# The combine at the end of a graph and expert kernel: VectorE's multiply-adds moved ahead of its additions, and the reads of the higher experts' results put on two queues

**Profile.** One profiled execution on the slowest core, in us unless ns is written; L12 is line 12 of the kernel. 1 busy time (PEld: TensorE's weight loads), 2 busy tenths in 40 slices (PEclk: granted clock), 3 DMA queues, 4 the chain that ended last, 5 costly groups with the idle time before them and its releaser, 6 DMA issues.

```text
span 1303.2 us, 27942 instructions
## 1 busy us (share of the span) xinstructions
PE 1185.4 (91%) x7835; PEld 825.8 (63%) x7835; DVE 726.9 (56%) x1533; ACT 401.6 (31%) x785; POOL 202.0 (15%) x245
## 2 busy tenths in 40 slices
PE   6798999999999999999999999988998578998990
PEld 3686776675666666666666666645665467877770
DVE  7888999983444344432543444324555756744455
ACT  1675656550000000000221111101111154565553
POOL 2000000000211211111000000000111154455540
PEclk8998999999999999999999999989999779999995
DMA  6111010014443344423431233211433121122257
GB/s 155 44 48 31 23 40 30 28 29 127 96 100 90 59 107 99 99 56 77 130 116 51 85 103 101 64 27 44 132 112 112 53 80 61 59 70 71 76 159 209
DMA packets 76318, 106.02 MB, mean 81 GB/s; under 512 B 12928, under 2 KB 61879, under 8 KB 76107
## 3 DMA queue, kind: packets, MB, share of 16 engines
q1 hardware_dynamic: 62500, 72.44, 18.6%
q0 software_dynamic: 11376, 25.55, 8.7%
q10 hardware_dynamic: 2356, 6.93, 2.1%
HBM read 76.99 MB, written 37.49 MB: 88 GB/s over the span
## 4 chain that ended last, share of the span: by engine, by line
PE 69%; DVE 12%; issue 9%; DMA 3%; DVEq 2%; POOL 2%; ACT 2%; ACTq 1%; another core or an unknown queue 0%; SPq 0%; POOLq 0%
PE ps L1921 41%; PE ps L1899 7%; PE ps L2084 5%; PE ps L2070 5%; PE ps L1867 4%; DVE v_b L1165 3%; PE ps L1972 2%; PE ps L1835 1%; POOL v_a L769 1%; DMA h_ring<-h_dram 1%; PE ps L2056 1%; DMA adj<-y_dram 1%; PE ps L1846 1%; DVE adj L1072 1%; DMA adj<-xs_dram,v_a 1%
## 5 line engine op out<-in xcount | busy, mean ns | idle before, releaser
L1921 PE MATMUL ps<-v_a,adj 125*125 125x512 f16 x1375 | 297.3, 379 | 0.0
L1921 PE MATMUL ps<-v_b,adj 125*125 125x512 f16 x1250 | 270.2, 379 | 1.4 <-DVE v_b L1190 1.4
L1921 PEld LDWEIGHTS ps<-v_a,adj 125*125 (+1 forms) x1375 | 187.6, 136 | 109.0
L1921 PEld LDWEIGHTS ps<-v_b,adj 125*125 x1250 | 170.6, 136 | 100.9 <-issue 1.9
L894 ACT ACTIVATE t_hi<-ps,cinv 125x256 f32<-125x256 f32 x125 | 59.1, 473 | 457.1 <-PE ps L1921 400.5
L1172 DVE SCALAR_TENSOR_TENSOR t_hi<-ps,cinv,t_hi 125x256 f32<-125x256 f32 x125 | 60.3, 482 | 238.4 <-ACT t_hi L894 238.4
L1165 DVE TENSOR_TENSOR v_b<-v_b 125x2560 f16<-125x2560 f16 x125 | 180.2, 1485 | 6.9 <-PE ps L1867 6.2
L1972 PE MATMUL ps<-v_b,adj 125*125 125x512 f16 x625 | 146.3, 394 | 6.4 <-DVEq L1358 3.0
L869 ACT ACTIVATE adj<-ps 125x625 f32 (+1 forms) x125 | 112.1, 905 | 66.6 <-PE ps L1867 65.7
L2084 PE MATMUL ps<-adj,v_b 128*128 x672 | 112.2, 274 | 14.5 <-issue 6.7
L1972 PEld LDWEIGHTS ps<-v_b,adj 125*125 125x125 f16 (+1 forms) x625 | 87.2, 142 | 58.1 <-issue 6.8
(11 more groups left out here) (285 smaller groups left out, 983.0 us busy)
## 6 DMA issues: line engine op xcount, KB each, us to landing
h_ring<-h_dram SPq DMA_DIRECT2D x125, 125.0 KB
v_a<-L_ffn_W SPq DMA_DIRECT2D x32, 256.0 KB, 3.3
v_b<-L_ffn_W SPq DMA_DIRECT2D x32, 256.0 KB, 3.4
adj<-w_dram SPq DMA_DIRECT2D x16, 512.0 KB, 5.1
w_dram<-w_hi SPq DMA_DIRECT2D x32, 128.0 KB, 1.9
hx_dram<-h_dram POOLq DMA_DIRECT2D x25, 125.0 KB, 2.3
hx_dram<-x POOLq DMA_DIRECT2D x25, 125.0 KB, 3.2
hx_dram<-L_gnn_b_out POOLq DMA_DIRECT2D x25, 125.0 KB, 4.1
```

The lines of the kernel that those rows point to most:

```text
L1921: last = te.matmul(ps[0:NP, u, :], of_tile(adj[0:NP, 0:ADJ], i, u, a * NP, NP), source[:, a, :], start=(a == 0), stop=(a == T - 1))
```

**Timings so far.**

| what | us |
|---|---|
| median of 3 runs | 1296.95 |
| lowest and highest | 1295.95, 1297.76 |
| the profiled execution's own time | 1305.29 |
| its span | 1303.2 |
| TensorE busy | 1185.4 (91%) |
| VectorE busy | 726.9 (56%) |
| ScalarE busy | 401.6 (31%) |
| GpSimd busy | 202.0 (15%) |

**Reference program.**

```python
x = x + gnn(layernorm(x), src, dst, ...)
# in the expert layer, for each node: two of eight experts
top_vals, top_idx = top_k(logits, 2)
w = softmax(top_vals)
y = y_e[top_idx[0]] * w[0] + y_e[top_idx[1]] * w[1]
out = x + y
```

**Patch.** VectorE does the multiply-adds of all five groups first, with one drain behind them, and then the five additions, each behind its wait for ScalarE. The reads of the higher results are split: groups 0, 2 and 4 stay on ScalarE's queue, groups 1 and 3 go to SyncE's, behind a wait there for all scatters, and ahead of the stores.

```diff
@@ SyncE
             for i in range(NB):
                 for part in HALVES:
                     sp.dma_start(y_in[i][0][part], y_v[0, part, i * WIN:(i + 1) * WIN, :]).then_inc(yc_in[0][i], 16)
+            for r in range(FR):
+                sp.wait_ge(y_out[r], 16 * (FT // FR))
+            for i in range(1, NB, 2):
+                for part in HALVES:
+                    sp.dma_start(y_in[i][1][part], y_v[1, part, i * WIN:(i + 1) * WIN, :]).then_inc(yc_in[1][i], 16)
             for i in range(NB):
                 sp.wait_ge(S["comb_ok"], i + 1)
                 for part in HALVES:
@@ ScalarE
             for r in range(FR):
                 act.wait_ge(y_out[r], 16 * (FT // FR))
-            for i in range(NB):
+            for i in range(0, NB, 2):
                 for part in HALVES:
                     act.dma_start(y_in[i][1][part], y_v[1, part, i * WIN:(i + 1) * WIN, :]).then_inc(yc_in[1][i], 16)
             for i in range(NB):
@@ VectorE
                 for t in range(WIN):
                     n = i * WIN + t
                     v.scalar_tensor_tensor(x1[:, n, :], y_in[i][0][:, t, :], w_top1[:, n:n + 1], x1[:, n, :], ALU.mult, ALU.add)
+            v.drain()
+            for i in range(NB):
                 dve.wait_ge(S["y2_ok"], i + 1)
-                v.drain()
                 group = x1[:, i * WIN:(i + 1) * WIN, :]
                 v.tensor_tensor(group, group, y_in[i][1], ALU.add).then_inc(S["comb_ok"], 1)
```

**Outcome.** About level: a run takes 0.16% less time than it did.

| kernel | median, us | lowest to highest | runs |
|---|---|---|---|
| before | 1295.12 | 1292.25 to 1297.76 | 22 |
| after | 1293.06 | 1289.34 to 1297.7 | 22 |

The ratio is 0.9984, with a 95% interval of 0.9976 to 0.9991: the change makes the kernel 2.1 us faster, with an interval of 1.2 to 3.1 us (0.9991 and 0.9976 of 1295.12).

A forecast was written before the change was run, and what follows sets the result against it. It took the serial combine to set the end: ScalarE done near 1295, addition near 1296.4, last store 4.4 us later at 1300.8, saving 2.4 us of 1303.2. It predicted 1294.4 us, range 1292.2 to 1296.8.

The forecast's parts named there:

- alternation on VectorE set the end: VectorE in the combine: one group every 3.55 us behind ScalarE; all multiply-adds first would end the last addition 4.2 us earlier.
- sharing between the queues takes some of it back: Higher reads: groups 0 and 1 share the DMA engines, so group 0, which started ScalarE at 1280.9, lands nearer to 1283.
- The way to the other side: Combine: shared engines bring groups late by 4 to 5 us together, ScalarE ends near 1298, stores bunch; about 1298 us; slower: 0.07.
- the second queue shortens the start by 0.4 us: Higher reads: with DMA engines full from 1278 to 1294, a second queue shortens only the ramp, by about 0.4 us.
- ScalarE ends near 1295, with a gap of 1 us for the last group: ScalarE in the combine: five scalings of 2.1 us, plus about 1 us as the last group's read meets two stores.
- the last store lands 4.4 us behind the last addition, as before: End of the combine: the addition ends near 1296.4 and the last store lands 4.4 us behind it, at 1300.8.
- the likelier class: Whole kernel: faster by over 0.2% with chance 0.53, against within 0.2% with 0.40 and slower with 0.07.

**Why the prediction was right in its direction and range, and where it missed.**

The kernel became 2.1 us faster (ratio 0.9984, interval 0.9976 to 0.9991), from 1295.12 to 1293.06 us. All lengths here are those of the combine, counted from the issue of the first read of higher results; the five groups of rows are numbered 0 to 4, in the order in which ScalarE scales them. **The main cause is the sum of two opposite parts. VectorE's new order shortens the combine by 4.2 us in the traces. Reading the groups through two queues at once takes 2.75 us of that back: group 0 lands at 8.15 us instead of 5.1, and group 2 at 13.1 instead of 9.9, with three scalings of 2.0 us still behind it.** With the new order alone, and all higher reads left on ScalarE's queue, the combine took 23.3 us, against 27.5 before and 26.1 with the whole change. With the reads split and the old order it took 30.7. Timed, the new order alone was 5.1 us faster than before (ratio 0.9961, 0.9947 to 0.9975), and the split alone 3.0 us slower (1.0023, 1.0012 to 1.0033). Of the 2.75 us, 2.3 lie at ScalarE's end (19.2 against 16.9) and 0.45 behind the last addition (5.4 against 4.9).

**That alternation on VectorE set the end: right.** The prediction read that five multiply-adds (2.06 us) and one addition (1.49 us) repeat every 3.55 us behind ScalarE's first group, and that the lower results are in place in time to do all 25 multiply-adds within the wait. After, they run as one piece, and each addition waits for ScalarE alone. The lower results were not read "around 1257", as it said: their reads were issued from 1252.68 to 1259.0, and SyncE's queue still moved 0.03 MB of them between 1268 and 1270. That was early enough for a start at 1272.01. The full worth was put at 4.2 us, and with the new order alone the combine fell by 4.2 us. The equal number is in part luck: the last addition ended 4.7 us earlier (18.4 against 23.1), 0.5 of it because ScalarE ended earlier too (16.9 against 17.4), and the last store landed 0.5 us later behind it (4.9 against 4.4).

**That sharing between the queues takes some of it back: right, but too small.** The prediction had the first group land near 1283, 7.3 us after the first read was issued, instead of 5.2. It was 8.15 us. Every kernel that split the reads from the start shows 8.05 to 8.15 us, every other 4.9 to 5.2, among them one with all higher reads on SyncE's queue (4.9). So neither queue is slow; reading different groups through both at once is what delays the group that is wanted first. The queues show it (queue, packets, MB, share of 16 engines). First the new order alone, from the first issue to ScalarE's start 5.1 us later, then the whole change in its first 5.0 us:

```profile
q10 hardware_dynamic: 243, 1.10, 81.8%
```

```profile
q1 hardware_dynamic: 129, 0.59, 44.9%
q10 hardware_dynamic: 106, 0.53, 33.1%
```

The bytes are nearly the same, 1.10 and 1.12 MB, but in the second they are spread about evenly over two queues. ScalarE's queue (q10), which has group 0 at its head, has moved 0.53 MB of them, half of the 1.10 MB that it had moved when group 0 was there with the new order alone. The Trainium skill, page "DMA: Bandwidth & Descriptors", section "Issuing engines are not separate DMA queues", says that DMAs issued by several engines run on the same 16 DMA engines and interleave, and that this saves only time of the issuing sequencer. The trace agrees: 0.59 and 0.53 MB went side by side, the reads took 3.2 us to issue instead of 4.46, and hardly more had been moved for it (1.12 MB against 1.10).

The same goes on behind group 0, and there the forecast missed it: its sum let the sharing move only the start of ScalarE. The way to the other side that the prediction named, later groups late too and ScalarE's end near 1298 us of the trace (22.3 us after the first read), had this path right and its size too large, as ScalarE ended at 19.2 us. By 1277.86, 12.15 us after the first read, SyncE's queue had moved 1.29 MB, which makes up all of groups 1 and 3 (0.64 MB each), while group 2, wanted before group 3, landed only at 13.1 us. Had group 0 alone come sooner, the end would not have: with SyncE's reads held back until group 0 had landed, ScalarE started at 5.0 us, got group 1 at 12.4 us, and ended at 20.5 us, later than the 19.2 of the whole change.

**That the second queue shortens the start by 0.4 us: wrong, it gave nothing.** In the first 2 us after the first issue the DMA engines were busy at 0.44 with the whole change, and at 0.49 with the new order alone. The last read was issued 1.2 us sooner (the reads' issues took 3.2 us instead of 4.46), but the engines were full by then and couldn't use it.

**That ScalarE ends near 1295, with a gap of 1 us for the last group: right in the sum, by luck, and wrong in the place.** ScalarE ended 19.2 us after the first issue, which is where the prediction had it (19.3). But its own terms, group 0 at 1283, five scalings of 2.1 us and a gap of 1 us, add up to 1294.5 (18.8), which it wrote as near 1295. The late start was underestimated by 0.85 us; the half microsecond of rounding, scalings of 2.04 us in place of 2.1 (0.3 us in all) and a gap of 0.87 in place of 1 made up for it. The gap was put on the last group, because its read would meet two stores. It lay before group 2, and the last group came without one. With four of the five stores left out this gap was still 0.64 us, so it is mainly the split's and not the stores'.

**That the last store lands 4.4 us behind the last addition, as before: this is the step that failed.** It took 5.4 us. Before, the additions came every 3.55 us, and behind the last of them only the last store's own 0.64 MB was left to move. Now they come 2.0 to 3.0 us apart, while the first store, issued at 1277.52, meets reads that are still under way: between 1277.86 and 1278.83 SyncE's queue moved 0.02 MB against 0.21 MB of ScalarE's. So the stores stand behind one another: 1.06 MB was left when the last addition ended, and the engines were full up to 2 us before the end. With the first four stores left out the last one took 4.5 us. The backlog is not the whole of it. With the new order alone even more was left, 1.26 MB, and yet the last store took 4.9 us. There, with full engines, stores moved at 357 GB/s between 1282.36 and 1285.36; with the whole change at 304 GB/s between 1285.71 and 1288.71. Why the stores are slower in one kernel stays open. The missed microsecond is also the difference between the 25.1 us that the prediction gives for the combine and the 26.1 us of the trace, or between 2.4 and 1.4 us of gain there, since the terms ahead of it came out even.

**The predicted time.** The forecast of 1294.4 us started from a median of 1296.95 for the kernel before, taken from three runs, and so meant a gain of 2.55 us, 0.15 more than the 2.4 us of its own sum. With 22 runs that kernel's median is 1295.12. Of the 1.3 us between 1294.4 and the measured 1293.06, the lower start accounts for 1.8, and the gain, 0.5 us smaller than forecast, goes the other way.

**The chances.** The measured gain is 0.16%, within 0.2%, while the likelier class by the prediction was faster by over 0.2%. With a forecast that lay at the bound itself (2.55 of 1296.95 us is 0.20%), the two classes were nearly as likely. The interval of the measured gain, 0.09 to 0.24%, reaches into both.

That the DMA engines themselves set a floor near 26 us, which the trace of the whole change suggests (busy at 0.96 up to 2 us before the end), was tested and fell: the new order alone moved the same 6.4 MB and was done in 23.3 us.

**What to carry to other kernels.**

When transfers are consumed one group after another and the DMA engines are already full, put them in one queue, in the order of use. A second queue here moved bytes of later groups ahead of earlier ones, so the groups wanted first came 3 us late, and their consumer had more work left behind its last wait. In such a chain look for the last wait that ends on a transfer and count what stands behind it; when the first transfer lands says little. Work whose inputs are ready belongs inside the wait, and not between the pieces that come out of it. A change of several parts that comes out near zero should be run part by part: here one part was worth more than twice the whole (5.1 us against 2.1), and the other was a loss of 3.0.

Compare the stretch that the change touches from a common event and not the spans: 10.0 of the 11.4 us between the two profiled spans here had arisen before that event.

**What the runs showed of the hardware that was not expected.**

The busy time of the DMA engines is not a measure of bytes. The same 6.4 MB took 22.7 us of full engines with the whole change and 21.6 us with the new order alone (DMA share times length, summed over the windows). The rate with full engines is not one number. These are two windows of 3 us of the kernel with the new order alone, each with the one queue that moved nearly all of its bytes (window, busy us by engine, clock, DMA share, GB/s; queue, packets, MB, share of 16 engines):

```profile
1273.36:1276.36 3.00, 0.00 (x0) 0.00 (x0) 1.99 (x2) 2.79 (x8) 0.00 (x0) 0.50 1.05 270
...
1279.36:1282.36 3.00, 0.00 (x0) 0.00 (x0) 1.55 (x2) 2.75 (x7) 0.00 (x0) 0.50 1.07 377
```

```profile
q10 hardware_dynamic: 202, 0.81, 105.3%
...
q1 hardware_dynamic: 1154, 1.13, 106.8%
```

The reads, in packets of 4.0 KB (0.81 MB in 202), went at 270 GB/s, and the stores, in packets of 1.0 KB (1.13 MB in 1154), at 377 GB/s, both with full engines. That is not a fixed rate for either direction. Of the kernel with the whole change these are two windows, the first of reads alone from both queues and the second of stores alone, in packets of 1.0 KB again:

```profile
1267.71:1270.71 3.00, 0.00 (x0) 0.00 (x0) 3.00 (x9) 0.00 (x0) 0.00 (x0) 0.50 1.01 331
...
1285.71:1288.71 3.00, 0.00 (x0) 0.00 (x0) 0.73 (x1) 0.00 (x0) 0.00 (x0) 0.50 0.99 304
```

Here the reads went faster than the stores, and within the same kernel stores alone had moved at 349 GB/s between 1279.71 and 1282.71. Near their end, stores alone went at 357 to 381 GB/s in the two kernels with the new order and one queue for the higher reads, and at 302 to 308 in the two with two queues. What makes these differences was not tried. Slower stores would account for more busy time with the same bytes, but that they make up the 1.1 us is not shown.

A store issued while reads were queued hardly moved for 3.3 us. With the new order alone the first store was issued at 1274.11; between 1274.11 and 1277.36 SyncE's queue moved one packet, and ScalarE's reads went on at their rate (0.83 MB in the 3.25 us). So the clash of stores with the last reads, on which the prediction put a gap of about 1 us, did not come in that form: the reads went first, and the stores paid at the end. The Trainium skill, page "DMA: Bandwidth & Descriptors", section "Queues, rings and completion order", says that each engine takes turns between the queues for which it has work, a packet at a time. The even halves of the split reads (0.59 and 0.53 MB in 5 us) agree with it. The 3.3 us in which the store had no turn do not show it at work; whether the store's packets were there yet for the engines in that time can't be told from these traces.
